# ScalarE writes the last convolution tap and the first bf16 part of B and C in the prologue of a Mamba layer

## The edit

VectorE no longer makes the convolution's first pass by itself: ScalarE writes tap 3 (`conv_w` times the new columns) from PSUM to `du`, just before it copies the same PSUM bank to `xs`. VectorE then makes three multiply-add passes in place of one multiply and three multiply-adds. The bf16 copy of B and C, which was the first step of `split_bc`, is made by ScalarE in `low_scalar`, ahead of its copy for the step size, and `split_bc` waits for `dt_low_ready` in place of `xdbl_ready`. The other waits have their counts adapted.

```diff
             def convolve(c):
-                for k in range(NCONV):
+                for k in range(NCONV - 1):
                     for hf in range(2):
...
                         if k == 0:
                             v.wait_ge(sem(f"xs_ready{hf}"), c + 1)
-                            v.tensor_scalar(dst, src, cw, None, ALU.mult).then_inc(sem("conv_steps"), 1)
                         else:
-                            v.wait_ge(sem("conv_steps"), 2 * NCONV * c + 2 * (k - 1) + hf + 1)
-                            v.scalar_tensor_tensor(dst, src, cw, dst, ALU.mult, ALU.add).then_inc(sem("conv_steps"), 1)
+                            v.wait_ge(sem("conv_steps"), 2 * (NCONV - 1) * c + 2 * (k - 1) + hf + 1)
+                        v.scalar_tensor_tensor(dst, src, cw, dst, ALU.mult, ALU.add).then_inc(sem("conv_steps"), 1)
 
             def split_bc(c):
...
-                v.wait_ge(sem("xdbl_ready"), c + 1)
-                i = v.tensor_copy(bc_parts[low, 0, tok], bank(c % 2)[low, :])
-                chain(i)
+                v.wait_ge(sem("dt_low_ready"), c + 1)
                 chain(v.tensor_tensor(bc_rest[low, tok], bank(c % 2)[low, :], bc_parts[low, 0, tok], ALU.subtract))
...
         def inproj_scalar(s, c):
...
                 if m < 2:
                     at = NCONV - 1 + c * CH
+                    tap = NCONV * m + NCONV - 1
+                    s.activation(du[:, m, c * CH:(c + 1) * CH], bank(inproj_bank(c, m)), ACT.Copy,
+                                 scale=w("conv_w", tap, tap + 1))
                     s.activation(xs[:, m, at:at + CH], bank(inproj_bank(c, m)), ACT.Copy).then_inc(sem(f"xs_ready{m}"), 1)
...
         def low_scalar(s, c):
...
             s.wait_ge(sem("xdbl_ready"), c + 1)
+            s.activation(bc_parts[DTR:XD, 0, tok], bank(c % 2)[DTR:XD, :], ACT.Copy)
             s.activation(dt_low[0:DTR, tok], bank(c % 2)[0:DTR, :], ACT.Copy).then_inc(sem("dt_low_ready"), 1)
```

More of the change, by code:

```diff
@@ L580, in inner_scalar @@
             for hf in range(2):
-                s.wait_ge(sem("conv_steps"), 2 * NCONV * c + 2 * (NCONV - 1) + hf + 1)
+                s.wait_ge(sem("conv_steps"), 2 * (NCONV - 1) * c + 2 * (NCONV - 2) + hf + 1)
                 s.activation(u[:, hf, tok], du[:, hf, tok], ACT.Silu, bias=w("conv_b", hf, hf + 1))\
@@ L762, in mamba_pool @@
                     g.wait_ge(sem("bc_stacked"), 2 * c + k + 1)
-            g.wait_ge(sem("conv_steps"), 2 * NCONV * NCH)
+            g.wait_ge(sem("conv_steps"), 2 * (NCONV - 1) * NCH)
             for it in range(ITS):
```

## The computation

```python
h = layernorm(x) * (1 + ca) + sa
h = h * rsqrt(mean(h * h) + 1e-05) * norm_w
xs, res = split(h @ in_proj_w.T)                  # 256 channels each
xc = causal_depthwise_conv(xs, conv_w)            # 4 taps
u = silu(xc + conv_b)
delta, Bm, Cm = split(u @ x_proj_w.T, [64, 80])   # 64, 16 and 16 columns
delta = softplus(delta @ dt_proj_w.T + dt_proj_b)
# then a scan over the tokens with 16 states per channel
# state = exp(delta * A) * state + delta * u * Bm;  y = sum(state * Cm)
```

## Where the time went without the edit

| | |
|---|---|
| median of 3 runs | 1108.99 us |
| the profiled execution's own time | 1109.69 us |
| span of the profile | 1108.1 us |
| VectorE busy | 806.2 us (73%) |
| ScalarE busy | 679.9 us (61%) |
| TensorE matmul busy | 819.8 us (74%) |
| first projection copied by ScalarE | at 32.64 us |
| last step-size bias (z) on ScalarE ends | at 72.48 us |
| first scan step on VectorE | at 94.49 us |
| spacing of two projections as ScalarE takes them (chunk 3) | 53.88, 54.73 us |

### One profiled run, no edit

How to read it: one execution, slowest core, us unless ns; L and a number is a source line. 1 busy time by engine, 2 the same in 40 slices (tenths; PEclk the granted TensorE clock), 3 DMA queues, 4 the chain that set the end, 5 groups by cost and what they waited for, 6 DMA issues and landing times. The chain is left out here.

```text
span 1108.1 us, 16935 instructions
## 1 busy us (share of the span) xinstructions
PE 819.8 (74%) x5899; PEld 395.4 (36%) x5899; DVE 806.2 (73%) x2730; ACT 679.9 (61%) x1055; POOL 254.5 (23%) x159
## 2 busy tenths in 40 slices
PE   2754676677786687889899999998877665662676
PEld 1311232233323122222222224655665454441445
DVE  6799999998997745352323324454798999999796
ACT  7584555657566478979999993322566556551352
POOL 2035966666682000000000000000140010100100
PEclk7886998999899799999999999998888778775787
DMA  3000000000012612103000000000000000000001
GB/s 115 0 1 0 0 1 0 0 1 0 1 39 51 129 67 62 29 1 90 1 1 1 1 1 1 1 1 2 1 2 2 1 3 1 2 2 0 1 1 38
DMA packets 14283, 18.12 MB, mean 16 GB/s; under 512 B 1136, under 2 KB 13040, under 8 KB 13936
## 3 DMA queue, kind: packets, MB, share of 16 engines
q1 hardware_dynamic: 14192, 16.97, 6.3%
HBM read 12.47 MB, written 4.49 MB: 15 GB/s over the span
## 5 line engine op out<-in xcount | busy, mean ns | idle before, releaser
L1216 ACT ACTIVATE arena<-ps 128x1024 f32<-128x1024 f32 (+3 forms) x320 | 262.1, 922 | 48.7 <-PE ps L1278 32.4
L771 POOL TENSOR_TENSOR arena<-arena 128x1024 f32<-128x1024 f32 x64 | 151.9, 2374 | 79.3 <-DVE arena L459 59.0
L459 DVE TENSOR_TENSOR_SCAN arena<-ps,arena 128x512 f32<-128x512 f32 x128 | 155.0, 1253 | 5.8 <-ACT ps L550 5.4
L715 PE MATMUL ps<-arena,pack 128*128 128x512 f32 x256 | 132.9, 644 | 2.5 <-DVE arena L466 2.5
L1253 PE MATMUL ps<-arena 51*128 51x512 bf16 (+3 forms) x576 | 93.3, 362 | 24.5 <-ACT arena L1216 20.6
L550 ACT ACTIVATE ps<-arena 128x512 f32<-128x512 f32 x128 | 86.7, 689 | 36.7 <-DVE arena L459 36.3
L702 PE MATMUL ps<-arena 96*128 96x512 bf16 x128 | 42.9, 418 | 87.7 <-DVE arena L466 76.0
L1062 DVE TENSOR_TENSOR arena<-arena 128x256 f32<-128x256 f32 x128 | 51.6, 423 | 74.5 <-ACT arena L1216 73.1
L1278 PE MATMUL ps<-arena 128*32 128x512 f32 (+3 forms) x768 | 87.0, 525 | 5.8 <-DVE arena L1062 4.9
L536 ACT ACTIVATE arena<-ps 128x512 f32<-128x512 f32 x64 | 38.2, 596 | 73.4 <-PE ps L702 73.3
L466 DVE TENSOR_TENSOR arena<-arena,ps 128x1024 f32<-128x1024 f32 x64 | 78.2, 1222 | 3.6 <-PE ps L715 1.4
(11 more groups left out here) (329 smaller groups left out, 1610.9 us busy)
## 6 DMA issues: line engine op xcount, KB each, us to landing
arena<-k_parts_dram SPq DMA_DIRECT2D x48, 64.0 KB
arena<-q_parts_dram SPq DMA_DIRECT2D x36, 64.0 KB
pack<-in_pack_dram SPq DMA_DIRECT2D x1, 1600.0 KB, 16.4
q_parts_dram<-pack SPq DMA_DIRECT2D x4, 384.0 KB, 2.6
k_parts_dram<-pack SPq DMA_DIRECT2D x4, 384.0 KB, 3.4
pack<-in_pack_dram SPq DMA_DIRECT2D x1, 1238.5 KB, 5.9
out_dram<-x SPq DMA_DIRECT2D x4, 256.0 KB, 2.3
pack<-in_pack_dram SPq DMA_DIRECT2D x1, 833.5 KB, 4.6
```

What stands on the lines that cost most here:

```text
L459: v.tensor_tensor_scan(states[:, it % 2, hf, :], bank(DECAY_BANK + hf), inflow[:, it % 2, hf * TC:(hf + 1) * TC], first, ALU.mult, ALU.add ...
L715: i = pe.matmul(bank(SUM_BANK + hf), ident, read[:, it % 2, hf * TC:(hf + 1) * TC], start=False, stop=n == NST - 1)
L771: g.tensor_tensor(inflow[:, it % 2, :].rearrange("p (a t) -> p a t", a=2), du[:, :, c * TC:(c + 1) * TC], b_wide[:, it % 2, :].unsqueeze(1 ...
L1216: s.activation(probs[:, k % 4, :, q0:CH], b[:, :, q0:CH], ACT.Exp, scale=HD ** -0.5)\
```

## Expected

The prologue was taken as bound by when ScalarE finishes the step sizes. The fourth x_proj 3.8 us later plus 0.1 for longer copies gave 1108.99 + 3.9 = 1112.9 us, range 1109 to 1117.

## Measured

Change in run time: +0.67%.

The changed kernel takes 1119.28 us (median of 11 runs, 1111.26 to 1122.52), the kernel before 1110.89 us over the same 11 rounds (1105.60 to 1111.89). The ratio is 1.0067, 95% interval [1.0048, 1.0087]: slower by about 7.4 us (the two medians differ by 8.4). The profiled execution took 1119.96 us with a span of 1118.3 us, against 1109.69 and 1108.1 before.

What follows compares the result with a forecast made beforehand.

Steps and rivals of the forecast that it cites:

- The order: Prologue, VectorE: chunk 0's split moves from 52.95 to 61.7 us, chunk 3's convolution ends about 67.8, fourth x_proj 3.8 later.
- The shift up to ScalarE's Silu of chunk 1: Prologue: ScalarE, and TensorE waiting for it, run 2.4 us late by chunk 3.
- The six convolution passes: VectorE, prologue: the convolution of chunk 3 takes 4.1 to 4.3 us after the split.
- the rest follows in step, with 0.1 us more: After TensorE's fourth x_proj, 3.8 us late: everything keeps that delay, plus 0.1 us for longer copies.
- strongest way to slower: Prologue: TensorE idles, four more matmuls at half clock, blocked ScalarE delays chunks 1 and 2; 4 us more, 1117; chance 0.28.
- The taps: ScalarE, prologue: eight taps of about 0.66 us delay chunk 0 by 1.3 us, each later chunk by 0.35.
- VectorE's saving: Prologue: VectorE loses eight multiplies (4.5 us) and four casts of 0.69, 7.3 us in all, little of it on the path.

## Review

### Why the prediction was wrong

The prediction was 1112.9 us, 3.9 more than the 1108.99 us of the kernel before, with a range of 1109 to 1117; 1119.28 us were measured. In the same rounds the kernel before took 1110.89 us, so 1.90 us of the miss are in the time that the sum started from. The larger part is in the step named below: the change added 7.4 us by the ratio and 8.4 by the medians.

**The main cause of the measured outcome** is one wait in the wrong place of VectorE's order. The change makes the split of B and C of chunk 0 wait for ScalarE's step-size copy, and the convolution of chunk 3 stands behind that split. VectorE idled 9.10 us there. With only the bf16 copy and this wait moved, all taps left on VectorE, the kernel took 1116.46 us, ratio 1.0069 [1.0043, 1.0095], as much as the whole change. With the same move and the convolution put ahead of the split it was level with the kernel before, 1111.17 us, ratio 1.0008 [0.9987, 1.0030]. With only the wait changed and no work moved, it took 1119.74 us, ratio 1.0100 [1.0063, 1.0137]; 4.9 us of that run's profiled execution lie behind this stretch and are not explained. The whole change with the same reorder fell from 1.0067 [1.0048, 1.0087] to 1.0020 [0.9999, 1.0042], about 5 us.

**The order: foreseen.** The prediction said that the split would move to 61.7 us, the convolution of chunk 3 would end at 67.8 and TensorE's x_proj of chunk 3 (the product that gives that chunk's step size, B and C) would start 3.8 us later. Measured: 62.38, 69.12 and 5.23 us later. Two terms were too small. The shift up to ScalarE's Silu of chunk 1 (the pass that gives `u`) was 2.83 us and not 2.4. The six convolution passes took 4.85 us and not 4.1 to 4.3: two GpSimd copies, from 64.30 us on, run beside them. Such copies had run beside the two multiplies of chunk 3 before as well, which took 1.67 us where those of chunk 0 took 0.88. The delay of about 0.8 us did not go away with those multiplies, as the saving assumed, but moved onto the passes that were left. The Trainium skill (SBUF — State Buffer, "SBUF: two separate sides") says that VectorE, in an operation with two SBUF inputs among others, and GpSimd contend for a shared pair of ports, which one instruction holds to its end. The rows agree that VectorE loses time beside the copies, 4.85 against 4.05 us for six passes; that a whole instruction holds the ports, no run here shows.

**The step that failed: "the rest follows in step, with 0.1 us more".** Behind the late x_proj nothing was to be lost any more. In the profiled execution 4.99 us were, all on TensorE: after an idle time of 2.30 us the granted clock stood at 0.50 (1.2 GHz), and the x_proj of chunk 3 and the last four step-size products took 3.70 + 7.19 us in place of 1.96 + 3.94. Two matmuls put into the gap brought the stretch from that x_proj to softplus back from 19.68 us to the 14.69 us of before. The prediction had this as its strongest way to slower, some 4 us more, 1117 us, at 0.28, but left it out of the likeliest case, although the trace before shows it: the first x_proj, after 2.00 us of idle, took 3.55 us where the next took 1.96. The trace also shows that the fall isn't certain, since that next one had 1.91 us of idle ahead of it. Its price came near by luck. It had four instructions at half clock, 1.6 us by these rows, and the rest from ScalarE holding back chunks 1 and 2; the trace has twelve at half clock and no loss from ScalarE, whose outputs for those chunks were ready when TensorE came to them. A delay in the feeding of a matrix engine that had been busy without a pause should have carried its clock price in the centre of the range, which at 1117 us also ended too low for 1119.28.

In the profiled execution, 10.22 us are 2.83 ahead of the Silu of chunk 1, 2.40 for the order and 4.99 for the clock. The Trainium skill (TensorE: Matmul & The Clock Gate, "What's actually happening") says that recent activity decides between the two levels and that the gate's phase is free-running against the kernel, so that the point of change varies. The traces agree: the first x_proj, with 2.00 us of idle ahead of it, took 3.55 us in the kernel before and 1.93 us in the one with the bf16 copy moved, and the two programs are the same up to there.

**The taps: near in sum, wrong in parts.** The prediction gave 1.3 us to chunk 0 and 0.35 to each later chunk, 2.4 in all. Chunk 0 cost 1.08 us. Chunks 2 and 3 cost nothing: ScalarE needed 3.06 and 3.07 us for them, as before. Chunk 1 took 1.70 us longer, because the four projections took 5.29 us where they had taken 3.60, after 4.14 us of idle on TensorE in place of 3.11. That this is a cost of the taps is not shown: in two kernels without a tap on ScalarE the same projections took 5.29 us (only the wait changed) and 6.13 us (the bf16 copy moved and the convolution first), the latter after 3.11 us of idle. With the taps alone moved the kernel took 1113.38 us, ratio 1.0020 [1.0002, 1.0038], and lost nothing behind the Silu of chunk 1.

**VectorE's saving: right.** The passes taken away (7.3 us by the rows, 6.1 us in the busy time) brought nothing that shows, as VectorE waits in this stretch for ScalarE and TensorE.

What stays open is how often the clock falls in many runs, and with it how the 7.4 us divide between the late work and its lower clock. The profiled execution of the change with the convolution of chunk 3 ahead of the split had half clock from about 62 us on although its order was mended, and the two matmuls put into the gap gave a ratio of 1.0045 [1.0018, 1.0071], which overlaps that of the change. Over the 11 runs of the change the mean granted clock went from 0.886 at 1111.26 us to 0.872 at 1122.52, but that mean does not say in which stretch it was low.

### What to carry to other kernels

When work moves to another engine, look first at the new wait that it brings: where it stands in the waiting engine's order, where its signal stands in the other engine's order, and what lies behind it that other engines need. Here that wait cost more than all the moved work, and putting the convolution of chunk 3 ahead of the split took most of it back (ratio 1.0067 to 1.0020). If a late input opens a gap on a TensorE that had been busy, price the matmuls behind it at half clock too, as a likely case and not as a rare one: all three traces that had such a gap, of 2.30, 3.10 and 3.81 us, show it.

### What the runs showed of the hardware that was not expected

- An idle time of 2.30 us on TensorE was followed by 10.9 us of matmuls at half clock (3.70 + 7.19 us), so the lower clock cost 4.99 us, twice the delay that had opened the gap (2.40 us). A longer idle time in the run with only the wait changed, 3.81 us, was followed by 3.70 + 4.21 us for the same matmuls, a cost of 2.01 us.
- The clock can also fall with no longer gap. In the change with the convolution of chunk 3 ahead of the split, matmuls began at 61.17 us after 1.95 us of idle. The clock was 1.00 in the window up to 62 us, 0.50 in those from 64 to 78 us, with TensorE busy throughout, and 1.00 again from 80 us on.
- The four projections of chunk 1 took 3.60 us after 3.11 us of idle before the change, 5.29 us after 4.14 us in the change, and 6.13 us after 3.11 us with the bf16 copy moved and the convolution first.
- A ScalarE pass that reads 128x512 from PSUM and scales by a column took 0.69 us, a plain one 0.59. With projections arriving 0.86 us apart at full clock, two such pairs and two Silu passes still finished in 3.06 us, the time of the kernel before.
